# Three pairs of second-layer units computed with seven block products each

**Profile.** One profiled execution on the slowest core, in us unless ns is written; L12 is line 12 of the kernel. 1 busy time (PEld: TensorE's weight loads), 2 busy tenths in 40 slices (PEclk: granted clock), 3 DMA queues, 4 the chain that ended last, 5 costly groups with the idle time before them and its releaser, 6 DMA issues.

```text
span 400.1 us, 4368 instructions; the slowest of 8 cores (398.0 to 400.1 us)
## 1 busy us (share of the span) xinstructions
PE 376.8 (94%) x1563; PEld 312.1 (78%) x1563; DVE 264.5 (66%) x467; ACT 206.7 (52%) x305; POOL 67.3 (17%) x55
## 2 busy tenths in 40 slices
PE   0099999999999999999999999999999999999996
PEld 0078788888888888888888888888888888888886
DVE  0579878598996999667648978545445445554432
ACT  0777984565585434444343548554554444555432
POOL 0052523000003990001375300000000000000000
PEclk9998888888888888888999999999999999999999
DMA  6999992000000000000000002322223222222324
GB/s 171 348 332 303 330 298 84 28 0 0 2 0 1 2 0 1 2 0 1 2 0 0 2 0 106 139 74 104 107 106 106 105 105 106 105 104 80 124 71 149
DMA packets 19174, 35.95 MB, mean 90 GB/s; under 512 B 1616, under 2 KB 1872, under 8 KB 19152
## 3 DMA queue, kind: packets, MB, share of 16 engines
q1 hardware_dynamic: 19152, 35.66, 26.9%
HBM read 18.88 MB, written 16.78 MB: 89 GB/s over the span
## 4 chain that ended last, share of the span: by engine, by line
PE 93%; ACT 2%; DMA 2%; POOL 1%; SPq 1%; issue 0%; DVE 0%; ACTq 0%; POOLq 0%
PE acc L375 30%; PE acc L376 30%; PE acc L377 30%; DMA ring<-x 2%; PE acc L360 2%; ACT unused_terms L407 1%; SPq L276 1%; POOL x_parts L325 0%; ACT L407 0%; POOL rstd L313 0%; PE acc L390 0%; PE acc L389 0%; PE acc L388 0%; ACT x_parts L470 0%; ACT acc L545 0%
## 5 line engine op out<-in xcount | busy, mean ns | idle before, releaser
L375 PE MATMUL acc<-x_parts,w_lo 128*128 128x512 f32 x508 | 206.7, 407 | 0.6 <-DVE w_lo L621 0.6
L376 PE MATMUL acc<-x_parts,w_hi 128*128 128x512 f32 x508 | 206.7, 407 | 0.0
L377 PE MATMUL acc<-x_parts,w_hi 128*128 128x512 f32 x508 | 206.6, 407 | 0.0
L630 DVE SCALAR_TENSOR_TENSOR x_parts<-ring,moments,x_parts 128x512 fp32r<-128x512 f32 x128 | 103.8, 825 | 90.3 <-ACT x_parts L425 85.0
L425 ACT ACTIVATE x_parts<-ring,moments 128x512 fp32r<-128x512 f32 x118 | 83.3, 720 | 125.9 <-PE acc L377 109.4
L375 PEld LDWEIGHTS acc<-x_parts,w_lo 128*128 128x128 f32 x508 | 101.6, 200 | 22.2 <-issue 1.1
L377 PEld LDWEIGHTS acc<-x_parts,w_hi 128*128 128x128 f32 x508 | 101.6, 200 | 21.0
L376 PEld LDWEIGHTS acc<-x_parts,w_hi 128*128 128x128 f32 x508 | 101.6, 200 | 20.8
L637 DVE TENSOR_TENSOR ring<-ring,acc 128x512 f32<-128x512 f32 x87 | 56.7, 682 | 15.5 <-ACT acc L444 15.1
L444 ACT ACTIVATE acc<-acc,bias 128x512 f32<-128x512 f32 x87 | 56.8, 658 | 18.3 <-PE acc L377 16.1
L562 DVE BATCH_NORM_STATS2 sum_stats<-ring 128x6 f32<-128x512 f32 x64 | 40.5, 679 | 4.0 <-POOL ring L318 4.0
(11 more groups left out here) (45 smaller groups left out, 93.1 us busy)
## 6 DMA issues: line engine op xcount, KB each, us to landing
ring<-x SPq DMA_DIRECT2D x64, 256.0 KB, 11.3
out<-ring SPq DMA_DIRECT2D x15, 1024.0 KB, 4.7
w_raw<-w SPq DMA_DIRECT2D x8, 256.0 KB, 11.4
out<-ring SPq DMA_DIRECT2D x3, 256.0 KB, 2.3
out<-ring SPq DMA_DIRECT2D x2, 128.0 KB, 1.7
bias<-b SPq DMA_DIRECT2D x1, 4.0 KB, 11.5
```

The lines of the kernel that those rows point to most:

```text
L375: pe.matmul(bank, w_lo[l][:, k, cols], x_hi(s), start=opens(u, k), stop=False)
L376: pe.matmul(bank, w_hi[l][:, k, cols], x_lo(s), start=False, stop=False)
L377: pe.matmul(bank, w_hi[l][:, k, cols], x_hi(s), start=False, stop=closes(u, k)).then_inc(steps_done, 1)
L630: dve.scalar_tensor_tensor(x_lo(s), ring[:, k, chunk_of(u)], moments[:, k, 0, 0:1], x_hi(s).bitcast(F32), ALU.add, ALU.subtract).then_inc( ...
```

**Old kernel.**

- time, median of 3 runs: 401.66 us
- the profiled execution: time: 401.83 us
- its span, slowest core: 400.1 us
- spans of the eight cores: 398.0 to 400.1 us
- TensorE (PE) busy: 376.8 us, 94%
- VectorE (DVE) busy: 264.5 us, 66%
- ScalarE (ACT) busy: 206.7 us, 52%
- GpSimd (POOL) busy: 67.3 us, 17%
- TensorE's part of the chain that ended last: 93%
- mean granted TensorE clock: 0.924 of full speed

**Reference program.**

```python
def gn(v):            # 32 groups of 16 channels, statistics over height, width and the group
    return (v - mean) / sqrt(var + 1e-5)

x = x + tanh(einsum('btsd,do->btso', gn(x), L0_conv_W) + L0_conv_b)
x = x + tanh(einsum('btsd,do->btso', gn(x), L1_conv_W) + L1_conv_b)
```

**Modification.** Units 20 and 21, 24 and 25, 28 and 29 are computed in pairs. The two chunks of a pair, each cut into its upper two and lower two channel blocks, form the four blocks of a 2 x 2 block matrix, and the weights are cut in the same way; the product is made from seven block products (Strassen's identity in Winograd's form) of two input blocks by two output blocks, in place of eight. The sums of x blocks are `t1` (GpSimd, a subtraction) and `t2`, `t3`, `t4` (VectorE, with the scale of each channel block put in; ScalarE scales the first term of `t3`). Four sums of weight blocks are made once by GpSimd, and they and one negated block are split once into high and low parts by ScalarE and VectorE. The first product is copied out of PSUM by ScalarE; VectorE makes the seven sums of products (`combine`) into SBUF, where tanh and the residual add take them. Two things move at the start of the first layer: GpSimd's second `invert` one place ahead, and two of VectorE's statistics between its lows. The diff, cut:

```diff
@@ -63,6 +63,21 @@
...
+SHARED = (20, 24, 28)
+
+
+PRODUCTS = (("x11", None, 0), ("x21", None, 1), ("t2", 1, 2), ("t1", 0, 3), ("t3", 2, 0), ("t4", 4, 1), ("x22", 3, 2))
+PRODUCT = {product[0]: product for product in PRODUCTS}
+
+
+W_SPLITS = ((0, 0), (0, 1), (1, None), (2, None), (3, 0), (3, 1), (4, None))
+W_SPLITS_OF_T3 = 3
+COLS = CHANNELS // 2
+
+
+COMBINED = ("c11", "u2", "u4", "u3", "c22", "c21", "c12")
...
+        elif u in SHARED:
+            steps += [(u, (name, j), o) for name, *_ in PRODUCTS for j in range(2) for o in range(2)]
+        elif u not in (CHUNKS - 1, CHUNKS + 1) and u - 1 not in SHARED:
             steps += [(u, k, o) for k in range(KT) for o in range(KT)]
     return steps
...
+        def bank_at(u, k, o):
+
+            if u not in SHARED:
+                return half_of(u, k), o
+            group = PRODUCT[k[0]][2]
+            return (halves[u] + group // 2) % 2, 2 * (group % 2) + o
 
         def bank_of(u, k, o):
-            return acc[half_of(u, k)][o][:, :]
+            half, column = bank_at(u, k, o)
...
+        def sum_of(name, o):
+
+            return {"c11": t1[:, o], "c22": t3[:, o], "u2": held[:, 0, o], "u3": held[:, 0, o], "c21": held[:, 0, o],
+                    "u4": held[:, 1, o], "c12": held[:, 1, o]}[name]
+
...
+        def w_of(u, k, o, part):
+            if u not in SHARED:
+                return (w_hi, w_lo)[part][layer_of(u)][:, k, o * P:(o + 1) * P]
+            name, j = k
+            m = PRODUCT[name][1]
+            if m is None:
+                return (w_hi, w_lo)[part][1][:, j + (2 if name == "x21" else 0), o * P:(o + 1) * P]
+            return shared_w_of(m, part)[:, j, o * P:(o + 1) * P]
+
+        def operand(u, k):
+
+            name, j = k
+            return {"x11": ring[:, j, chunk_of(u)], "x21": ring[:, 2 + j, chunk_of(u)],
+                    "x22": ring[:, 2 + j, chunk_of(u + 1)], "t1": t1[:, j], "t2": t2[:, j], "t3": t3[:, j],
+                    "t4": t2[:, j]}[name]
+
+        def shift(u, k):
+
+            name, j = k
+            return {"x11": moments[:, j, 0, 0:1], "x21": moments[:, 2 + j, 0, 0:1], "x22": moments[:, 2 + j, 0, 0:1],
+                    "t1": None, "t2": offset[:, 2 + j:3 + j], "t3": offset_of_t3[:, j:j + 1], "t4": None}[name]
 
...
@@ -329,8 +458,8 @@
             high(2, 0)
             high(3, 0)
             high(4, 0)
+            invert(0, 1)
             high(5, 0)
-            invert(0, 1)
             pool.wait_ge(w_lo_ready, len(W_GOES) * 2)
             high(5, 1)
             high(6, 0)
@@ -353,6 +482,28 @@
                 add(second, o)
             invert(1, KT - 1)
 
+            def w_sum(m, left, right, how):
+                pool.tensor_tensor(w_sums[:, m], left, right, how).then_inc(w_sums_ready, 1)
+
+            w11, w12 = w_raw[:, 0:2, 0:COLS], w_raw[:, 2:4, 0:COLS]
+            w21, w22 = w_raw[:, 0:2, COLS:CHANNELS], w_raw[:, 2:4, COLS:CHANNELS]
+            pool.wait_ge(steps_done, step_count[CHUNKS, KT - 1, KT - 1])
+            for k in range(KT):
+                pool.wait_ge(w_come[1][k], 16)
+            w_sum(0, w21, w22, ALU.add)
+            pool.wait_ge(w_sums_ready, 1)
+            w_sum(1, w_sums[:, 0], w11, ALU.subtract)
+            w_sum(2, w11, w21, ALU.subtract)
+            pool.wait_ge(w_sums_ready, 2)
+            w_sum(3, w12, w_sums[:, 1], ALU.subtract)
+            for u in SHARED:
+                pool.wait_ge(steps_done, step_count[u - 2, KT - 1, 0])
+                if pair(u):
+                    pool.wait_ge(*sum_made(SHARED[pair(u) - 1], 1))
+                for j in range(2):
+                    pool.tensor_tensor(t1[:, j], ring[:, j, chunk_of(u + 1)], ring[:, j, chunk_of(u)], ALU.subtract)\
+                        .then_inc(t1_ready, 1)
+
         @block.tensor
         def _(pe):
             pe.wait_ge(warm_data, 1)
@@ -362,19 +513,23 @@
...
+                pe.matmul(bank, w_of(u, k, o, 1), x_hi(s), start=opens(u, k), stop=False)
+                pe.matmul(bank, w_of(u, k, o, 0), x_lo(s), start=False, stop=False)
+                pe.matmul(bank, w_of(u, k, o, 0), x_hi(s), start=False, stop=closes(u, k)).then_inc(steps_done, 1)
...
+            def high_shared(u, k):
+
+                name, j = k
+                act.wait_ge(*slot_free(u, k))
+                if name == "t1":
+                    act.wait_ge(t1_ready, 2 * pair(u) + j + 1)
+                if name in ("t2", "t3", "t4"):
+                    act.wait_ge(t_ready, t_count(u, name, j))
+                if shift(u, k) is None:
+                    act.activation(x_hi(slots[u, k]), operand(u, k), ACT.Copy).then_inc(hi_ready, 1)
+                else:
+                    act.activation(x_hi(slots[u, k]), operand(u, k), ACT.Identity, bias=shift(u, k)).then_inc(hi_ready, 1)
+
+            def split_shared_w(first, end):
+
+                for m, j in W_SPLITS[first:end]:
+                    if m < 4:
+                        act.wait_ge(w_sums_ready, m + 1)
+                    hi = shared_w_of(m, 0)
+                    if m in (0, 3):
+                        scale = rstd[:, 1, j:j + 1] if m == 0 else rstd[:, 1, 2 + j:3 + j]
+                        act.activation(hi[:, j], w_sums[:, m, j], ACT.Copy, scale=scale).then_inc(shared_hi_ready, 1)
+                    elif m == 4:
+                        act.activation(hi, w_raw[:, 2:4, COLS:CHANNELS], ACT.Copy, scale=-1.0).then_inc(shared_hi_ready, 1)
+                    else:
+                        act.activation(hi, w_sums[:, m], ACT.Copy).then_inc(shared_hi_ready, 1)
+
+            def scale_x22(u):
+
+                if pair(u):
+
+                    act.wait_ge(*sum_made(SHARED[pair(u) - 1] + 1, KT - 1))
+                else:
+                    act.wait_ge(shared_lo_ready, W_SPLITS_OF_T3)
+                    act.wait_ge(w_sums_ready, 4)
+                for j in range(2):
+                    act.activation(t3[:, j], ring[:, 2 + j, chunk_of(u + 1)], ACT.Copy, scale=rstd[:, 1, 2 + j:3 + j])\
+                        .then_inc(x22_scaled, 1)
+
+            def keep_product(u):
+
+                for o in range(2):
+                    act.wait_ge(steps_done, step_count[u, ("x11", 1), o])
+                    if pair(u):
+                        act.wait_ge(*sum_made(SHARED[pair(u) - 1], 2 + o))
+                    act.activation(held[:, 0, o], bank_of(u, ("x11", 1), o), ACT.Copy).then_inc(product_kept, 1)
...
+                elif shared(u):
+                    first, name = name_of(u, o)
+                    act.wait_ge(combined, combine_count(first, name, o % 2))
+                    sums_of = th_of(u, o)
...
+            for u in halves:
+                if u == CHUNKS:
+                    continue
+                n = items.index((u, ("x11", 0) if u in SHARED else 0)) if u > CHUNKS + 1 else items.index((u + 1, 0)) - KT
+                last = left_before(u)
+                if u not in SHARED:
+                    squash_each(*last[:-1])
+                    high_at(n + 7)
+                    squash_each(last[-1])
+                    if u + 2 == SHARED[0]:
+                        split_shared_w(0, W_SPLITS_OF_T3)
+                    if u + 1 == SHARED[0]:
+                        split_shared_w(W_SPLITS_OF_T3, len(W_SPLITS))
+                    high_at(n + 8)
+                    if u + 2 in SHARED:
+                        scale_x22(u + 2)
+                    for i in range(9, 11):
+                        high_at(n + i)
+                    continue
+                squash_each(*last[:2])
+                high_at(n + 7)
+                squash_each(*last[2:])
+                keep_product(u)
+                high_at(n + 8)
+                high_at(n + 9)
+                high_at(n + 10)
+                high_at(n + 11)
+                squash_each((u, 0), (u, 1))
+                for i in range(12, 18):
+                    high_at(n + i)
+                squash_each((u + 1, 2), (u + 1, 3))
+                high_at(n + 18)
+                high_at(n + 19)
+                high_at(n + 20)
...
+            def low_shared(u, k):
+
+                s = slots[u, k]
+                dve.wait_ge(*high_made(u, k))
+                if shift(u, k) is None:
+                    dve.tensor_tensor(x_lo(s), operand(u, k), x_hi(s).bitcast(F32), ALU.subtract).then_inc(lo_ready, 1)
+                else:
+                    dve.scalar_tensor_tensor(x_lo(s), operand(u, k), shift(u, k), x_hi(s).bitcast(F32),
+                                             ALU.add, ALU.subtract).then_inc(lo_ready, 1)
...
+            def low_shared_w(first, end):
+
+                for n, (m, j) in [*enumerate(W_SPLITS)][first:end]:
+                    dve.wait_ge(shared_hi_ready, n + 1)
+                    hi, lo = shared_w_of(m, 0).bitcast(F32), shared_w_of(m, 1)
+                    if m in (0, 3):
+                        scale = rstd[:, 1, j:j + 1] if m == 0 else rstd[:, 1, 2 + j:3 + j]
```

(255 more changed lines are left out.)

7 lines of the change are left out of this document (2 added, 5 removed).

**Estimate beforehand.** TensorE was taken to bound the second layer: 401.7 - 8.1 = 393.6 us at best, with 0 to 1 us of stall a pair allowed and under 0.5 us for the start; predicted 394.4 us, between 392.6 and 398.0 us.

**Outcome.** Run time went down by 2.1%.

The kernel takes 393.04 us (median of 8 runs, 392.12 to 393.81; one more execution on record took 394.33 us) against 401.5 us before; the ratio is 0.9794, with a 95% interval from 0.9781 to 0.9806. Two of the eight executions before, of 424.73 and 433.55 us, ran at a lower clock than the others: ratios leave such executions out and the medians given with them do not, and without these two the median before is 401.27 us, so that the gain is 8.2 us. The profiled execution's span is 390.8 us against 400.1 us.

The account below looks back on a forecast made before the run.

Parts of the forecast that it names:

- TensorE is the limit: Second layer: matmuls start 0.226 us apart without a gap, so two plain units, 2 x 48 matmuls, take 21.7 us.
- 12 matmuls a pair at 0.226 us: Paired units, TensorE: 84 matmuls in place of 96, worth 2.7 us a pair and 8.1 us for three pairs.
- the least possible: Whole kernel: the most that can be gained is 8.1 us, 401.7 - 8.1 = 393.6 us.
- VectorE falls some 6 us behind inside a pair: Second layer: VectorE lags some 6 us in a pair, catches up in the plain units; lag mostly hidden.
- 27 us of work against 19.0 us: One pair: VectorE's lows, operand sums, combines and adds cost some 27 us, against 19.0 us of TensorE.
- the tight spot: Unit after a pair: first matmuls need banks that the last products' combines read; about 2 us of slack.
- The allowance of 0 to 1 us of stall a pair: Unit after a pair: 0 to 1 us of stall allowed for each pair, despite about 2 us of slack.
- a pair with the two plain units costs VectorE 38 us against 40.7 us: Second layer: VectorE's work for a pair and two plain units behind it, 27 + 11 = 38 us against 40.7.
- GpSimd's sums were put where nobody waits: Second layer: GpSimd's sums and the splits of summed weights fall in units where nobody waits; no time given.
- the start is worth under 0.5 us: Start of the first layer: the reordering there is taken as worth under 0.5 us.
- The way to a slower time: Pairs: waits between dependent combines bring VectorE to 0.8 us an operation, stalling TensorE 5 us a pair; 409 us.

**Why the prediction was right, and where it was off.**

The main cause: the kernel was limited by TensorE, and the change takes 36 of 1563 matmuls off it, at 0.2267 us each, 8.16 us. The measured gain is 8.2 us between the medians of 401.27 and 393.04 us, and 8.3 us by the ratio. A pair takes 19.04 us where two plain units take 21.76 us, on every core, without one wait of TensorE in the second layer. With these 36 matmuls put back and all else of the change kept, the kernel was, on a second chip, at 0.9987 of the time before (0.9968 to 1.0007).

- That TensorE is the limit, and that 12 matmuls a pair at 0.226 us are worth 8.1 us and no more: right, to 0.1 us. The pace was read from the spacing of starts and not from the 0.39 us that each row shows as a duration. The time came out below the 393.6 us given as the least possible, since the forecast started from 401.7 us and not from 401.27 us.
- That VectorE falls some 6 us behind inside a pair, and that this is hidden: the lag and its hiding are right, the working is not. The list of the first pair ends at 290.3 us, 6.2 us after TensorE left the pair, and TensorE does not wait. But the figures given, 27 us of work against 19.0 us, make 8 us. Four of the six operand sums are made ahead of the pair's list, which takes 23.7 us and begins 1.6 us after the pair: 4.6 us of lag come up inside it.
- That the tight spot is the banks behind a pair, with about 2 us of slack: right. It is 1.95 us in the first pair; with 1.2 us more of VectorE's work ahead of it TensorE still does not wait (ratio 0.9785), and with 3.7 us more TensorE stalls there, by 1.76 us behind the first pair.
- The allowance of 0 to 1 us of stall a pair: this is the term that was mis-sized. It measured 0 us in all three pairs. The forecast of 394.4 us stood 0.8 us above 393.6 us for it, less whatever the start was held to give, and the time came out 1.4 us lower, at 393.04 us; 0.4 us of the difference is the time before, 401.27 in place of 401.7 us. The slack had been counted and was not yet used up; the right conclusion from it was zero, with a bound on how much more load it stands, not an allowance.
- That a pair with the two plain units costs VectorE 38 us against 40.7 us: right for the second pair, where it is busy for 18.85 + 18.83 = 37.7 us, and too low for the first, with 40.5 us. One part is missing from the count: GpSimd's sums were put where nobody waits, but while GpSimd makes the subtraction for the second pair, two lows of VectorE take 3.48 us in place of 1.41. The other is one-time work on the weights (the split of the negated block, 0.69 us, at the pair's start).
- That the start is worth under 0.5 us: neither shown nor refuted. With the moves at the start undone the ratio was 0.9789 (0.9759 to 0.9818) on the second chip, against 0.9794 (0.9781 to 0.9806) with them on the first.
- The way to a slower time, VectorE at 0.8 us an operation with its dependent combines, did not come about: combines run at 0.64 us each, two in 1.28. Each waits for one that was made two or more instructions earlier; that this is the reason was not tested.

The gain stands right at the border of 2%: the ratio is 0.9794, its interval holds 0.98, and 8.16 us of 401.5 us is 2.03%. So it stays open which of two outcomes this is: within 2%, which the prediction gave 0.62, or faster by over 2%, which it gave 0.34.

**What to carry to other kernels.**

When one engine has no gap, the gain of taking work off it is the count of instructions times the spacing of their starts, and the work that this loads on another engine is free until a buffer that the first engine waits for comes late. So find the one place where the lag meets the first engine, and measure the slack there: here 19.0 of 19.0 us busy still left 1.95 us, and the share of busy time alone said nothing of it. Then the slack also says what is left to spend: six more VectorE instructions a pair already took back over 40% of the gain (ratio 0.9883 in place of 0.979).

**What the runs showed of the hardware.**

GpSimd and VectorE, both reading SBUF, lengthened one another's instructions. In the kernel after, GpSimd's subtraction of 2 x 128 x 512 met VectorE's work once for each pair, three times; the timeline of GpSimd at all three, and of VectorE at the second and the third:

```profile
252.39 3.37 POOL L504 TENSOR_TENSOR t<-ring 128x512 f32<-128x512 f32 x2 [5.61 <-PE acc L532]
293.19 3.06 POOL L504 TENSOR_TENSOR t<-ring 128x512 f32<-128x512 f32 x2 [37.43 <-PE acc L532]
333.99 5.12 POOL L504 TENSOR_TENSOR t<-ring 128x512 f32<-128x512 f32 x2 [37.74 <-PE acc L532]
```

```profile
293.31 3.48 DVE L884 SCALAR_TENSOR_TENSOR x_parts<-ring,moments,x_parts 128x512 fp32r<-128x512 f32 x2
...
334.04 1.41 DVE L916 SCALAR_TENSOR_TENSOR t<-ring,minus_rstd,t 128x512 f32<-128x512 f32 x2
```

At 293 us GpSimd's two took 3.06 us, and VectorE's two took 3.48 us instead of 1.41. At 334 us two sums of VectorE, which also read two operands in SBUF, took their 1.41 us, and GpSimd's two took 5.12 us. So at each of these two places one of the two loses about 2 us, and not the same one; which one it is can't be read from the starts, as GpSimd's record begins while a VectorE instruction runs in both places. Both can lose: with six more statistics on VectorE in each pair, GpSimd's two took 4.73 us and VectorE's two lows 3.50 us at one place. The Trainium skill, page "SBUF — State Buffer", section "SBUF: two separate sides", says that VectorE's instructions with two SBUF inputs and GpSimd's instructions that read SBUF take a shared pair of ports as an exclusive lock for the whole instruction, whichever starts first. At the two places of the kernel after the rows agree that one engine is held up and the other is not; the order of starts they don't show. No run here took GpSimd's subtraction away, so what it costs the time was not measured; behind the first pair it eats room, not time, since TensorE waits nowhere in the second layer.
